# Folding the causal mask of a state-space layer's decays into spare contraction rows, and moving two weight copies to VectorE

## The diff under test

The product with the identity and `never` goes from EL, with both constants. Rows 64 to 127 of `sel`, `cum` and `less`, which are contracted anyway, carry the mask instead: `sel` gets the indicator of an interval of positions per row, and `cum` and `less` get -2**100 where a row's position lies on one side, so that the sums of the products put a large negative number above the diagonal. GpSimd makes the intervals ahead of its first norm work, and the masks in `cum` and `less` by two selects over 64 x 512 elements each, behind a second memset and ahead of step NORM; ScalarE spreads the intervals over `sel` in an activation of its own; its copy of `cum` into `less` shrinks to 32 rows. EL waits for these constants. And the high parts of the two z pieces of the weights, which ScalarE made in step G, are made by VectorE in step WL, which moves ahead of the first EL.

```diff
--- before.py
+++ after.py
@@ -275,6 +275,7 @@
 
     def __init__(self, c):
         self.pick = c.sb("route_pick", [P, E2])
+        self.above = c.sb("mask_intervals", [P, P])
         self.sel = c.sb("route_sel", [P, E2, P], F32R)
         self.sel_at = c.at["route_sel"]
         keep = c.sb("keep", [P, 2])
@@ -292,6 +293,7 @@
     def build(self, pool):
         for out in (self.pick[:, :], self.keep_x, self.keep_w):
             pool.memset(out, 0.0).then_inc(self.s_zero, 1)
+        pool.memset(self.above[:, :], 1.0).then_inc(self.s_zero, 1)
         pool.wait_ge(self.s_zero, 3)
         pool.affine_select(out=self.pick[:, :], in_=self.pick[:, :], compare_op=ALU.not_equal, fill=1.0, base=0,
                            pattern=[[-1, E2]], channel_multiplier=1).then_inc(self.s_pick, 1)
@@ -303,9 +305,25 @@
         pool.affine_select(out=self.pick[:, :], in_=self.pick[:, :], compare_op=ALU.not_equal, fill=1.0, base=-E2,
                            pattern=[[-1, E2]], channel_multiplier=1).then_inc(self.s_pick, 1)
 
+    def build_intervals(self, pool):
+
+        half = self.above[P // 2:P, :]
+        pool.wait_ge(self.s_zero, 4)
+        pool.affine_select(out=half, in_=half, compare_op=ALU.is_ge, fill=0.0, base=-1,
+                           pattern=[[1, P]], channel_multiplier=-1).then_inc(self.s_zero, 1)
+        pool.wait_ge(self.s_zero, 5)
+        pool.affine_select(out=half, in_=half, compare_op=ALU.is_ge, fill=0.0, base=P // 2,
+                           pattern=[[-1, P]], channel_multiplier=1).then_inc(self.s_zero, 1)
+        pool.wait_ge(self.s_zero, 6)
+
     def spread(self, act):
         act.wait_ge(self.s_pick, 2)
-        act.activation(self.sel[:, :, :], self.pick[:, :].unsqueeze(2).broadcast_to([P, E2, P]), ACT.Copy)\
+        act.activation(self.sel[0:P // 2, :, :], self.pick[0:P // 2, :].unsqueeze(2).broadcast_to([P // 2, E2, P]), ACT.Copy)\
+           .then_inc(self.s_sel, 1)
+
+    def spread_intervals(self, act):
+        act.wait_ge(self.s_zero, 6)
+        act.activation(self.sel[P // 2:P, :, :], self.above[P // 2:P, :].unsqueeze(1).broadcast_to([P // 2, E2, P]), ACT.Copy)\
            .then_inc(self.s_sel, 1)
 
 
@@ -1681,7 +1699,6 @@
         da = last[:, 2 * P:2 * P + NT * 2 * E2].rearrange("p (t a e) -> p t a e", t=NT, a=2)
         junk = last[:, 4 * P:5 * P]
         et = c.sb("et", [P, KI, TOK])
-        never, ident_r = c.sb("never", [P, P], F32R), c.sb("ident_r", [P, P], F32R)
         xdec = c.sb("xdec", [P, NT - 1, INNER])
 
         past_hi = c.over("past_hi", c.at["w_hi"], [P, W1])
@@ -1720,13 +1737,13 @@
             yield "XP", 3
             yield "DECAY", 0
             yield "RA", 0
+            yield "WL", 0
             yield "EL", 0
             yield "EL", 1
             yield "BC", 0
             yield "EL", 2
             yield "EL", 3
             yield "G", 0
-            yield "WL", 0
             yield "EL", 4
             yield "ST", 0
             yield "M", 0
@@ -1849,6 +1866,8 @@
                                pattern=[[1, P]], channel_multiplier=-1).then_inc(const, 1)
             pool.affine_select(out=gt[:, :], in_=gt[:, :], compare_op=ALU.is_gt, fill=0.0, base=0,
                                pattern=[[-1, P]], channel_multiplier=1).then_inc(const, 1)
+            pool.wait_ge(const, 4)
+            route_const.build_intervals(pool)
 
             for n in range(HALVES):
                 tiles = slice(n * INB, (n + 1) * INB)
@@ -1857,10 +1876,14 @@
                     .then_inc(sems["rstd"], 1)
             pool.wait_ge(sems["u_lo"], KH * HALVES)
             pool.memset(cum[:, :].bitcast(F32), 0.0).then_inc(const, 1)
-            pool.memset(never[:, :].bitcast(F32), 0.0).then_inc(zeroed, 1)
-            pool.wait_ge(zeroed, 3)
-            pool.affine_select(out=never[:, :], in_=never[:, :], compare_op=ALU.is_ge, fill=-1e30, base=0,
-                               pattern=[[1, P]], channel_multiplier=-1).then_inc(const, 1)
+            pool.memset(less[:, :].bitcast(F32), 0.0).then_inc(const, 1)
+            NEVER = -2.0 ** 100
+            for done, mask, base, to_l in ((6, cum, -1, 1), (7, less, P // 2, -1)):
+                pool.wait_ge(const, done)
+                rows_ = mask[P // 2:P, :].rearrange("p (t l) -> p t l", t=NT)
+                pool.affine_select(out=rows_, in_=rows_, compare_op=ALU.is_ge, fill=NEVER, base=base,
+                                   pattern=[[0, NT], [to_l, P]], channel_multiplier=-to_l).then_inc(const, 1)
+            pool.wait_ge(const, 8)
 
             def split_next_lo(parts):
                 for n in parts:
@@ -1921,10 +1944,10 @@
 
             use_tables(act, LN_EXP)
             act.wait_ge(ident_ready, 3)
-            act.activation(ident_r[:, :], ident[:, :], ACT.Copy).then_inc(sems["sel"], 1)
             route_const.spread(act)
             act.activation(sel_f[:, :, :], route_const.pick[:, 0:H1].unsqueeze(2).broadcast_to([P, H1, D1]), ACT.Copy)\
                .then_inc(sems["sel"], 1)
+            route_const.spread_intervals(act)
             split_hi(range(1))
             act.activation(rows[:, 2, :], rows[:, 2, :], ACT.Exp).then_inc(sems["sp_act"], 1)
 
@@ -1968,11 +1991,11 @@
                     act.wait_ge(sems["bc_rstd"], 1)
                     take_bc(range(2))
                     act.wait_ge(sems["cum"], 1)
-                    act.activation(less[:, :], cum[:, :], ACT.Copy, scale=-1.0).then_inc(sems["less"], 1)
+                    act.wait_ge(sems["const"], 6)
+                    act.activation(less[0:2 * E2, :], cum[0:2 * E2, :], ACT.Copy, scale=-1.0).then_inc(sems["less"], 1)
                     take_bc(range(2, NT))
-                if what == "G":
-                    split_hi(range(FIRST, FIRST + 2))
                 if what == "M" and t == 0:
+                    act.wait_ge(sems["w_hi"], FIRST + 2)
                     split_hi(range(FIRST + 2, len(PIECES)))
                 if what == "DECAY":
                     act.wait_ge(sems["decay_full"], 1)
@@ -2096,6 +2119,10 @@
                                                        ALU.mult, ALU.mult)
                     ins.then_inc(sems["da"], 1)
                 if what == "WL":
+                    if t == 0:
+                        for n in range(FIRST, FIRST + 2):
+                            dve.wait_ge(w_landed[LANDS[n]], 16)
+                            dve.tensor_copy(w_hi[:, PIECES[n]], staged[:, PIECES[n]]).then_inc(sems["w_hi"], 1)
                     split_lo(range(FIRST + 2 * t, FIRST + 2 * t + 2))
                 if what == "RA":
                     dve.wait_ge(sems["rstd"], HALVES + 1)
@@ -2216,17 +2243,15 @@
                         ins.then_inc(sems[name + "_full"], 1)
                 if what == "EL":
                     out = claim(pe, "el", t)
-                    pe.wait_ge(sems["sel"], 2)
-                    pe.wait_ge(sems["const"], 6)
-                    pe.matmul(out[:, :], ident_r[:, :], never[:, :].unsqueeze(1).broadcast_to([P, HEADS, P]),
-                              start=True, stop=False, skip_group_check=True)
-                    pe.wait_ge(route_const.s_sel, 1)
+                    pe.wait_ge(sems["sel"], 1)
+                    pe.wait_ge(sems["const"], 8)
+                    pe.wait_ge(route_const.s_sel, 2)
                     pe.wait_ge(sems["cum"], 1)
                     chunk, heads_ = group(t)
                     tokens = slice(chunk * P, (chunk + 1) * P)
                     for i in range(HEADS):
                         pe.matmul(out[:, i * P:(i + 1) * P], sel[:, heads_.start + i, :], cum[:, tokens],
-                                  start=False, stop=False, skip_group_check=True)
+                                  start=i == 0, stop=False, skip_group_check=True)
                     pe.wait_ge(sems["less"], 1)
                     ins = pe.matmul(out[:, :], less[:, tokens], sel[:, heads_, :].rearrange("p h l -> p (h l)"),
                                     start=False, stop=True, skip_group_check=True)
```

## The computation

```python
def segsum(x):                     # entry [i, j] = sum x[j+1..i]; -inf above the diagonal
    ...
    s = jnp.cumsum(xx, axis=-2)
    tri = jnp.tril(jnp.ones((T, T), dtype=bool), 0)
    return jnp.where(tri, s, -jnp.inf)
...
z, x, B, C, dt = parts of  u_n @ in_proj_w.T         # 512, 512, 128, 128, 8 columns
dA = softplus(dt + dt_bias) * -exp(A_log)
L = jnp.exp(segsum(A))                               # the decays, per head and chunk
Y_diag = jnp.einsum('bclhn,bcshn,bhcls,bcshp->bclhp', C, B, L, x)
...                                                  # states of earlier chunks: Y_off
y = Y_diag + Y_off + x * D
return u + (y * silu(z)) @ out_proj_w.T
```

## Where the time went without the edit

| | |
|---|---|
| device time, median of 3 runs | 250.5 us (250.1 to 254.26) |
| profiled execution, device time | 250.52 us |
| its span, slowest core (all cores) | 248.8 us (247.2 to 248.8) |
| TensorE busy | 229.1 us, 92% of the span |
| VectorE, ScalarE, GpSimd busy | 68%, 63%, 54% |
| TensorE busy from 22.4 to 35.3 us (EL, G, ST, ET) | 12.90 of 12.90 us, granted clock 1.00 |
| TensorE busy from 35.3 to 43.6 us (ZP, first Y) | 8.30 of 8.30 us, granted clock 1.00 |
| ScalarE busy in the same two stretches | 10.53 and 6.57 us |
| VectorE busy in the same two stretches | 7.66 and 8.06 us |

### Profiler output for the unedited kernel

How to read it: one execution, slowest core, us unless ns; L and a number is a source line. 1 busy time by engine, 2 the same in 40 slices (tenths; PEclk the granted TensorE clock), 3 DMA queues, 4 the chain that set the end, 5 groups by cost and what they waited for, 6 DMA issues and landing times.

```text
span 248.8 us, 4330 instructions; the slowest of 8 cores (247.2 to 248.8 us)
## 1 busy us (share of the span) xinstructions
PE 229.1 (92%) x1532; PEld 188.7 (76%) x1532; DVE 169.2 (68%) x362; ACT 155.7 (63%) x307; POOL 134.6 (54%) x172
## 2 busy tenths in 40 slices
PE   7799999997899999999898999989999699999992
PEld 7788878886576576667586554668999599999991
DVE  3686389778678888877475332482548876775785
ACT  6556877535636887875257988846786176468430
POOL 5125573636508777767850545576655265785502
PEclk9999999999999999999999999999999979999998
DMA  6898200000000000007994000000006333360001
GB/s 140 256 335 281 79 1 3 0 3 0 0 3 0 1 0 0 1 3 207 314 326 169 0 0 3 1 3 0 1 3 253 120 137 111 142 256 0 3 1 42
DMA packets 3333, 19.88 MB, mean 80 GB/s; under 512 B 1008, under 2 KB 1264, under 8 KB 2032
## 3 DMA queue, kind: packets, MB, share of 16 engines
q1 hardware_dynamic: 3312, 19.61, 23.5%
HBM read 19.34 MB, written 0.26 MB: 79 GB/s over the span
## 4 chain that ended last, share of the span: by engine, by line
PE 57%; DVE 17%; ACT 13%; issue 5%; POOL 4%; DMA 3%; SPq 0%; POOLq 0%; ACTq 0%; DVEq 0%
PE ffn_bank L83 8%; PE ffn_bank L85 7%; PE ffn_bank L84 7%; PE attn_bank L83 5%; PE attn_bank L85 4%; PE attn_bank L84 4%; PE attn_bank L1212 3%; PE attn_bank L1194 3%; DMA attn_staged<-w 3%; ACT ffn_h_hi L1420 2%; ACT ffn_relu L1406 2%; PE attn_bank L96 2%; DVE ffn_pair L508 2%; ACT ffn_square L1410 1%; DVE ffn_relu L1497 1%
## 5 line engine op out<-in xcount | busy, mean ns | idle before, releaser
L85 PE MATMUL ffn_bank<-ffn_xT_hi,all_w_lo 128*128 128x256 f32 (+2 forms) x136 | 39.6, 291 | 0.0
L324 POOL TENSOR_TENSOR all_w_lo<-all_w,third_w_hi 128x512 fp32r<-128x512 f32 x16 | 22.5, 1438 | 14.7 <-ACT third_w_hi L320 14.7
L324 POOL TENSOR_TENSOR all_w_lo<-all_w,ffn_w_hi 128x512 fp32r<-128x512 f32 x16 | 22.1, 1410 | 13.2 <-ACT ffn_w_hi L320 13.2
L459 ACT ACTIVATE ffn_h_hi<-ffn_h 128x512 fp32r<-128x512 f32 x15 | 9.5, 632 | 27.2 <-DVE ffn_h L553 27.2
L85 PEld LDWEIGHTS ffn_bank<-ffn_xT_hi,all_w_lo 128*128 128x128 f32 (+1 forms) x136 | 26.1, 192 | 0.6
L1369 POOL TENSOR_TENSOR ffn_h_lo<-ffn_h,ffn_h_hi 128x512 fp32r<-128x512 f32 x14 | 18.1, 1295 | 6.6 <-ACT ffn_h_hi L1420 6.6
L83 PE MATMUL ffn_bank<-ffn_xT_hi,ffn_w_hi 128*128 128x256 f32 x64 | 18.9, 296 | 2.3 <-DVE ffn_h L553 2.3
L964 POOL TENSOR_TENSOR attn_at<-attn_at,attn_tri 128x256 f32<-128x256 f32 (+1 forms) x12 | 10.9, 916 | 17.4 <-ACT attn_at L1023 17.4
L84 PE MATMUL ffn_bank<-ffn_xT_lo,ffn_w_hi 128*128 128x256 f32 x64 | 18.7, 292 | 0.0
L556 DVE TENSOR_TENSOR ffn_h_lo<-ffn_h,ffn_h_hi 128x512 fp32r<-128x512 f32 x15 | 11.2, 745 | 10.5 <-ACT ffn_h_hi L459 10.5
L83 PE MATMUL ffn_bank<-ffn_xT_hi,third_w_hi 128*128 128x256 f32 x64 | 18.0, 281 | 0.0
(11 more groups left out here) (387 smaller groups left out, 763.6 us busy)
## 6 DMA issues: line engine op xcount, KB each, us to landing
all_w<-w SPq DMA_DIRECT2D x8, 1536.0 KB, 8.4
all_w<-w SPq DMA_DIRECT2D x1, 3216.0 KB, 19.4
attn_staged<-w SPq DMA_DIRECT2D x3, 512.0 KB, 8.6
all_w<-w SPq DMA_DIRECT2D x1, 1024.0 KB, 21.0
all_x<-x SPq DMA_DIRECT2D x2, 256.0 KB, 3.3
attn_staged<-w SPq DMA_DIRECT2D x1, 280.0 KB, 6.8
out<-all_x SPq DMA_DIRECT2D x2, 128.0 KB, 1.8
all_carry<-carry SPq DMA_DIRECT2D x1, 0.5 KB, 10.5
```

Of the source, the lines that this page charges most:

```text
L85: return pe.matmul(out, w_lo, x_hi, start=False, stop=stop, skip_group_check=True)
L324: return eng.tensor_tensor(self.lo[:, at, cols], self.staged[:, at, cols], self.hi[e % len(self.hi)][:, cols], ALU.subtract)
```

## On the chip

Run time went down by 0.65%.

| | before | after |
|---|---|---|
| device time, median of 22 runs each | 250.26 us | 248.57 us |
| ratio of the two (95% interval) | | 0.9935 (0.9915 to 0.9955) |
| profiled execution, device time | 250.52 us | 250.51 us |
| spans of the 8 cores | 247.2 to 248.8 us | 245.2 to 246.9 us, and 248.8 us on core 4 |
| first DECAY product to first output, every core | 21.59 to 21.60 us | 19.79 to 19.81 us |

All ratios leave out the few executions in which the cores of a die ran at a lower clock and the time came out longer. The interval of the ratio is a gain of 1.1 to 2.1 us, which holds the 1.80 us by which the stretch from DECAY to the first output got shorter.

The account below looks back on a forecast made before the run. TensorE, never resting between 22.4 and 43.6 us, was taken to bound the stage. Of 2.0 us of products removed, some 1.7 us was to reach the output: 250.5 - 1.7 = 248.8 us, range 247.8 to 250.3.

Parts of the forecast that it names:

- What is taken out: TensorE, EL: eight mask products go, 0.31 us for the first and 0.24 for each later one, 2.0 us; nothing added.
- What is given back: TensorE at G: there at about 26.1 us, cT ready at 26.22, roughly 0.15 us lost; output moves up some 1.7.
- The copies in VectorE's hole: VectorE's 4.14 us of idling takes both z copies and the low parts; ScalarE, 1.14 us lighter, keeps up with the exponentials.
- VectorE's long run of work ahead of the first output: VectorE, second state to 43.4 us, 0.25 us ahead of the output: start and end move up about 1.6 us.
- GpSimd's selects: GpSimd before NORM: two selects have room, ending near 19.9 us; NORM delayed 1.2 us, about half hidden by ScalarE's work.
- upper estimate: GpSimd: each new select takes at most four times the 0.62 us of the 128-column select.
- way to a slower kernel: Selects over twice the upper estimate: NORM slips about 4 us, bt, ct and G 3.5; net 2.5 us slower, 253.0 us.
- Later stages just shift: Stages after the first output follow one another and should only move earlier; no size of their own.

## Review

### Why the forecast of 248.8 us came out, and which of its steps did not

The main cause of the outcome: TensorE is busy without a break from the DECAY products (four small ones of 32 columns, right ahead of the first EL) to the first output (VectorE's first operation on the outputs by chunk), and the change takes the eight products that added the causal mask, of 0.23 to 0.31 us each, out of that stretch, whose length fell from 21.60 to 19.80 us on every core. With the mask alone moved into the spare rows, and the two weight copies left with ScalarE, the stretch was 19.79 us and the kernel took 0.9932 of the time before (0.9916 to 0.9948), as much as the whole change gained on that chip (0.9929). With the copies alone the stretch stayed at 21.60 us and the ratio was 1.0004. With the mask product put back in four of the eight EL, the steps that make the decays, the stretch was 20.73 us, 0.93 us longer, or 0.23 us for each product.

- **What is taken out (2.0 us) and that nothing is added.** The eight pieces of the chain add up to 1.95 us on core 3, which bears the forecast out. Filling the spare contraction rows 64 to 127 cost TensorE nothing: behind the first group, the four products with the running sums of an EL fill 0.40 us of the chain with zeros in these rows and 0.39 to 0.40 us with the mask in them. The Trainium skill's page "TensorE: Matmul & The Clock Gate" says in its section "Why this matters for your kernels" that a product over 32 rows takes as long as one over 128. The trace agrees: in the third stage a product that contracts a single row (1 x 128 by 512 columns) took 0.39 us, and the products over 128 rows and 512 columns around it 0.39 to 0.40 us.
- **What is given back (0.3 us forecast, about 0.15 us measured).** This step had the right kind of loss, a wait for ScalarE, in the wrong place. The forecast let TensorE wait about 0.15 us at G, the products of B and C, for `cT`, the transposed C, whose time it held fixed by ScalarE's queue; for the other 0.15 us it named no cause. `cT` ended 4.15 us after the start of the DECAY products before and 3.84 us after, because ScalarE's own exponentials came earlier too (the first two filled 1.33 us before, with a wait for TensorE inside, and 1.05 us after). G began at 25.13 us with `cT` done at 24.84 us. The loss lies one step ahead: the transposes of B and C fill 0.98 us of the chain instead of 0.87. They wait for the last of their inputs, which ScalarE ended at 22.73 us, 1.73 us after the start of the DECAY products and hardly earlier than before (1.76 us); the first weight load of the transposes stood idle for 0.2 us until then, where none stood idle before. Another 0.08 us is a mis-sized term: of the 0.31 us of the first mask product that much goes to whatever comes first behind the DECAY products, and the next products in line pay it now (0.48 us for four instead of 0.40). So 1.95 less 0.08 and 0.11 is 1.76 us, against 1.80 us measured and 1.7 us forecast. That the forecast came so near is in part luck: about 0.15 us was lost as it said, but not where it said.
- **The copies in VectorE's hole.** The two copies of the z weights did fit into VectorE's idle time (2.71 us of it were still left), but the forecast made their move part of the reason that the gain arrives, and it is not: ScalarE, left with them, kept pace, and the low parts were in time as well. The step also missed what the copies do to GpSimd (last section).
- **VectorE's long run of work ahead of the first output.** It was forecast to end about 1.6 us earlier and to stay ahead of TensorE. Measured from the DECAY products, its end moved from 21.35 to 19.79 us, by 1.56 us, while the output moved by 1.79 us on the same core. The run starts at the second chunk state; the eighth mask product lay behind that state, so taking it out moved TensorE's last products but not VectorE. The 0.24 us of wait for TensorE that stood ahead of the output has shrunk to 0.02 us or less on every core. The gain still arrived whole, as TensorE's products end at the same moment, but the next product taken out behind the second state would meet VectorE.
- **GpSimd's selects.** The forecast's upper estimate of 2.5 us each was four times too high: 0.65 and 0.63 us for 64 x 512 elements, hardly more than the 0.62 us of the former 128 x 128 select. Its way to a slower kernel was the start of NORM, GpSimd's work on the scales of B and C, held up by these selects; that was never near, as NORM's first operation still waited 2.53 us for ScalarE. The sum given for it does not fit its condition either: at twice the upper estimate the selects would end about 6 us late, and the 4 us that it names need some 1.6 times.
- **Later stages just shift.** From the first output to the end of the span it is 204.90 to 205.32 us before and 204.80 to 205.23 us after.

### What to carry to other kernels

Where TensorE is busy without a break and the granted clock is full, a product taken out is worth its slot in the chain of waits (0.23 us here), not its busy time in the list of groups (528 ns here, as products overlap); and a mask can ride in contraction rows that are streamed anyway, if it can be written as a sum of products over them (here 64 spare rows in each of two products). Before two edits are credited together, each is to be run alone: here one carried all of the 1.8 us and the other none. And when an engine's products end earlier, read how much slack the next engine has left at the same wait: here VectorE's went from 0.24 us to 0.02 us.

### What the runs showed of the hardware

**A small GpSimd operation held by VectorE.** The product of 128 x 16 elements took 0.42 us in the kernel before, 2.33 us in the changed one, 2.31 us with the copies alone and 0.47 us with the mask alone. In the changed kernel it was issued at 22.94 us, when VectorE was about to run two copies and two subtractions back to back (23.10 to 25.05 us), and it ended at 25.27 us. That the copies and subtractions hold it is read from these four kernels; which of the two kinds does is open, as no run has only one of them. The Trainium skill's page "SBUF — State Buffer" says in its section "SBUF: two separate sides" that VectorE and GpSimd share a pair of ports; a VectorE instruction in a two-port mode, or one with two inputs in SBUF beside a GpSimd instruction that reads SBUF, keeps it for the whole instruction if it starts first, while "the other fully blocks". The trace agrees in kind (the subtractions have two inputs in SBUF), and the hold outlasted a whole train of four instructions, not one. It cost no time here, but only just: the three GpSimd products that follow began at 25.35 us, about 1.02 us each, so the first ended near 26.37 us, and TensorE took it up at 26.71 us.

**Half clock on one core.** In the profiled execution of the changed kernel core 4 needed 8.86 us from its first projection product to the running sums, where the other seven cores needed 7.35 to 7.37 us. TensorE had stood idle for 1.97 us ahead of those products, waiting for VectorE, with the weights landed late. The granted clock in two windows of core 4 (columns: stretch, its length, busy time and count of TensorE products, weight loads, VectorE, ScalarE and GpSimd, granted clock, DMA share, GB/s):

```profile
12.00:14.00 2.00, 1.52 (x12) 1.50 (x12) 2.00 (x8) 0.34 (x1) 0.03 (x1) 0.99 0.47 166
14.00:16.00 2.00, 2.00 (x11) 1.97 (x10) 1.57 (x6) 0.60 (x4) 1.71 (x4) 0.50 1.10 386
```

At a granted clock of 0.50, that is the level of 1.2 GHz, a 128 x 264 product takes 0.42 us and not 0.28 us. Core 7 of the same execution, whose weights came as late (ScalarE began on them at 8.71 us, on core 4 at 8.74 us) and whose TensorE had stood idle even longer, 2.23 us, kept its clock. What decides between the two was not tried. Six other of the 22 runs of the changed kernel, of 249.86 to 250.22 us, have one or two cores with spans of 247.9 to 248.5 us; they were not traced, so whether they are such cases, and whether the change makes them more frequent, stays open.
